# The last chunk of every second round of a graph kernel, fetched row by row by SyncE instead of by a GpSimd gather

### What does this kernel compute?

```python
def _gcn_layer(x, W, b):                    # twice, each followed by relu
    h = x @ W
    deg = segment_sum(ones, dst) + 2.0
    dinv = rsqrt(deg)
    agg = segment_sum(h[src] * (dinv[src] * dinv[dst])[:, None], dst)
    return agg + h * (2.0 * dinv * dinv)[:, None] + b

def _L1_gnn(x):
    x_l = x @ W_l.T + b_l
    agg = segment_sum(x_l[src], dst)
    return agg / maximum(deg_in, 1.0)[:, None] + x @ W_r.T

x = layernorm(x + _L0_gnn(x))               # _gcn_layer, relu, _gcn_layer, relu
x = layernorm(x + _L1_gnn(x))
```

### What does the change do?

Rounds are taken in pairs. In the second round of a pair the last chunk of the last slot is no longer gathered by GpSimd: SyncE reads the 128 row numbers into registers, 16 at a time, and issues 128 DMAs of one row of 2 KB each, into `tail[:, 1, :]`. The last chunk of the first round's last slot is still gathered by GpSimd, but into `tail[:, 0, :]`, with a semaphore of its own. TensorE reads one of the two halves, chosen by a register, and waits for both kinds of arrival in the last slot of each round. The row numbers of GpSimd are loaded once a round (`src_body`) instead of once a slot; the load of the first round's next numbers is issued by SyncE after row 80 of the 128, behind a wait for that round's gathers.

```diff
+TAIL_REGS = 16
-        src_slot = sb("src_slot", [P, SLOTS, CHUNKS], i32)
+        src_body = sb("src_body", [P, 2, SLOTS, CHUNKS], i32)
+        tail_numbers = sb("tail_numbers", [1, P], i32)
+        tail = sb("tail", [P, 2, D], fp32)
...
 # sync
+            number = [sp.alloc_register(f"sp_number{q}") for q in range(TAIL_REGS)]
             for layer in range(3):
...
                 with sp.Fori(0, passes) as r:
-                    with sp.Fori(0, BODIES) as i:
-                        n = sp.snap(base + r * BODIES + i + 1)
-                        for s in range(SLOTS):
-                            sp.wait_ge(gathered[s], n * (16 * CHUNKS))
-                            sp.dma_start(src_slot[:, s, :], src[:, bass.ds(i * BODY + BODY + s * CHUNKS, CHUNKS)])\
-                              .then_inc(src_loaded[s], 16)
+                    with sp.Fori(0, BODIES // 2) as i:
+                        n = sp.snap(base + r * (BODIES // 2) + i + 1)
+                        sp.wait_ge(tail_loaded, n * 16)
+                        stand_alone(sp)
+                        sp.wait_ge(split_free, n * (2 * SLOTS) - SLOTS)
+                        stand_alone(sp)
+                        for q in range(P):
+                            if q % TAIL_REGS == 0:
+                                sp.load(number, tail_numbers[0:1, q:q + TAIL_REGS])
+                            row = sp.snap(number[q % TAIL_REGS], min_val=0, max_val=n_nodes - 1)
+                            sp.dma_start(tail[q:q + 1, 1, :], table[layer][bass.ds(row, 1), :])\
+                              .then_inc(tail_fetched[layer], 16)
+                            if q == P // 2 + TAIL_REGS:
+                                sp.wait_ge(gathered[SLOTS - 1], n * (32 * (CHUNKS - 1)) - 16 * (CHUNKS - 1))
+                                sp.wait_ge(final_gathered, n * 16)
+                                sp.dma_start(src_body[:, 0, :, :], ...).then_inc(src_loaded[0], 16)
+                        sp.dma_start(tail_numbers[:, :], src_tail[bass.ds(i + 1, 1), :]).then_inc(tail_loaded, 16)
+                        sp.wait_ge(gathered[SLOTS - 1], n * (32 * (CHUNKS - 1)))
+                        sp.dma_start(src_body[:, 1, :, :], ...).then_inc(src_loaded[1], 16)
...
 # gpsimd
+                        for b in range(2):
+                            pool.wait_ge(src_loaded[b], p * 16 + 16)
+                            for s in range(SLOTS):
+                                pool.wait_ge(split_free, n * SLOTS + (b * SLOTS + s + 1))
+                                stand_alone(pool)
+                                for c in range(CHUNKS):
+                                    final = s == SLOTS - 1 and c == CHUNKS - 1
+                                    if final and b == 1:
+                                        continue
+                                    place = tail[:, 0, :] if final else rows[:, s, c * D:(c + 1) * D]
+                                    pool.indirect_dma_start(
+                                        place, None, table[layer],
+                                        bass.IndirectOffsetOnAxis(ap=src_body[:, b, s, c:c + 1], axis=0))\
+                                        .then_inc(final_gathered if final else gathered[s], 16)
...
 # tensor
+                    final = rows[:, s, (CHUNKS - 1) * D:] if s < SLOTS - 1 else tail[:, bass.ds(odd, 1), :]
...
-                            last = pe.matmul(to, hot, rows[:, s, c * D:(c + 1) * D], start=False, stop=False)
+                            from_rows = final if c == CHUNKS - 1 else rows[:, s, c * D:(c + 1) * D]
+                            last = pe.matmul(to, hot, from_rows, start=False, stop=False)
...
+                        pe.reg_alu(parity, i, 1, ALU.bitwise_and)
+                        odd = pe.snap(parity, min_val=0, max_val=1)
+                        pe.reg_alu(half, pe.snap(i + 1), 1, ALU.logical_shift_right)
+                        odds = pe.snap(half, min_val=0, max_val=BODIES // 2)
+                        pe.reg_alu(half2, pe.snap(i + 2), 1, ALU.logical_shift_right)
+                        evens = pe.snap(half2, min_val=1, max_val=BODIES // 2)
+                        fetched = pe.snap((r * (BODIES // 2) + odds + 1) * (16 * P))
+                        finals = pe.snap((passes * (layer * (BODIES // 2)) + r * (BODIES // 2) + evens) * 16)
...
+                            if s == SLOTS - 1:
+                                pe.wait_ge(tail_fetched[layer], fetched)
+                                stand_alone(pe)
+                                pe.wait_ge(final_gathered, finals)
+                                stand_alone(pe)
```

More of the change, by code:

```diff
@@ L26, with gnn_program @@
 SELF_LOOP_W = 2.0
-def gnn_program(nc, n_nodes, x, src, dst, dst_groups, w1, b1, w2, b2, wl, bl, wr, out):
+def gnn_program(nc, n_nodes, x, src, src_tail, dst, dst_groups, w1, b1, w2, b2, wl, bl, wr, out):
     fp32 = mybir.dt.float32
@@ L48, in gnn_program @@
     assert n_nodes % P and GROUPS > SLOTS
-    assert GROWS * HALVES == GROUPS and BODIES * SLOTS == GROUPS and TILES >= 6
+    assert GROWS * HALVES == GROUPS and BODIES * SLOTS == GROUPS and TILES >= 6 and BODIES % 2 == 0
     table = [nc.dram_tensor(f"table{n}", (ROWS, D), fp32, kind="Internal").ap() for n in range(3)]
@@ L184, in gnn_program @@
         table_stored = [sem(f"table_stored{n}") for n in range(4)]
-        src_loaded = [sem(f"src_loaded{s}") for s in range(SLOTS)]
+        src_loaded = [sem(f"src_loaded{b}") for b in range(2)]
+        tail_loaded = sem("tail_loaded")
+        tail_fetched = [sem(f"tail_fetched{n}") for n in range(3)]
+        final_gathered = sem("final_gathered")
         gathered = [sem(f"gathered{s}") for s in range(SLOTS)]
@@ L283, in _ @@
             sp.dma_start(dst_g[0:GROWS], dst_groups.rearrange("(a p) e -> p a e", p=GROWS)).then_inc(group_rows_loaded, 16)
-            for s in range(SLOTS):
-                sp.dma_start(src_slot[:, s, :], src[:, s * CHUNKS:(s + 1) * CHUNKS]).then_inc(src_loaded[s], 16)
+            for b in range(2):
+                sp.dma_start(src_body[:, b, :, :], src[:, b * BODY:(b + 1) * BODY].rearrange("p (s c) -> p s c", c=CHUNKS))\
+                  .then_inc(src_loaded[b], 16)
+            sp.dma_start(tail_numbers[:, :], src_tail[0:1, :]).then_inc(tail_loaded, 16)
             for row in (0, LOW_ROW):
@@ L314, in _ @@
             passes = passes_of(sp)
+            number = [sp.alloc_register(f"sp_number{q}") for q in range(TAIL_REGS)]
             for layer in range(3):
-                base = sp.snap(passes * (layer * BODIES))
+                sp.wait_ge(table_stored[layer], 16 * (len(pieces) if layer == 0 else TILES + RES))
+                base = sp.snap(passes * (layer * (BODIES // 2)))
                 with sp.Fori(0, passes) as r:
-                    with sp.Fori(0, BODIES) as i:
-                        n = sp.snap(base + r * BODIES + i + 1)
-                        for s in range(SLOTS):
-                            sp.wait_ge(gathered[s], n * (16 * CHUNKS))
-                            sp.dma_start(src_slot[:, s, :], src[:, bass.ds(i * BODY + BODY + s * CHUNKS, CHUNKS)])\
-                              .then_inc(src_loaded[s], 16)
@@ L326, in _ @@
-            for s in range(SLOTS):
-                sp.wait_ge(src_loaded[s], sp.snap(passes * (3 * BODIES * 16) + 16))
+                    with sp.Fori(0, BODIES // 2) as i:
[13 more added lines that the diff above has]
+                                sp.wait_ge(final_gathered, n * 16)
+                                sp.dma_start(src_body[:, 0, :, :], src[:, bass.ds(i * (2 * BODY) + 2 * BODY, BODY)]
+                                             .rearrange("p (s c) -> p s c", c=CHUNKS)).then_inc(src_loaded[0], 16)
+                        sp.dma_start(tail_numbers[:, :], src_tail[bass.ds(i + 1, 1), :]).then_inc(tail_loaded, 16)
+                        sp.wait_ge(gathered[SLOTS - 1], n * (32 * (CHUNKS - 1)))
+                        sp.dma_start(src_body[:, 1, :, :], src[:, bass.ds(i * (2 * BODY) + 3 * BODY, BODY)]
+                                     .rearrange("p (s c) -> p s c", c=CHUNKS)).then_inc(src_loaded[1], 16)
@@ L328, in _ @@
+            for b in range(2):
+                sp.wait_ge(src_loaded[b], sp.snap(passes * (3 * (BODIES // 2) * 16) + 16))
+            sp.wait_ge(tail_loaded, sp.snap(passes * (3 * (BODIES // 2) * 16) + 16))
             stand_alone(sp)
@@ L351, in _ @@
                 base = pool.snap(passes * (layer * BODIES))
+                pool_pairs = pool.snap(passes * (layer * (BODIES // 2)))
                 with pool.Fori(0, passes) as r:
[L353 to L364, removed]
+                    with pool.Fori(0, BODIES // 2) as i:
+                        n = pool.snap(base + (r * BODIES + i * 2))
+                        p = pool.snap(pool_pairs + (r * (BODIES // 2) + i))
+                        for b in range(2):
+                            pool.wait_ge(src_loaded[b], p * 16 + 16)
```

(12 more changed lines are left out.)

### What does the profiler show before the change?

How to read it: one execution, slowest core, us unless ns; L and a number is a source line. 1 busy time by engine, 2 the same in 40 slices (tenths; PEclk the granted TensorE clock), 3 DMA queues, 4 the chain that set the end, 5 groups by cost and what they waited for, 6 DMA issues and landing times.

```text
span 3398.6 us, 70103 instructions
## 1 busy us (share of the span) xinstructions
PE 3148.9 (93%) x9820; PEld 1694.5 (50%) x9821; DVE 1785.3 (53%) x5065; ACT 1657.9 (49%) x2513; POOL 2376.9 (70%) x2508
## 2 busy tenths in 40 slices
PE   8399999999999979999999989978999999999999
PEld 8244444444444435454445445534555555555554
DVE  8644444444444435555555555544555555555554
ACT  0144555555545434555545555534555555555554
POOL 0277777777777757777777777747777777777772
PEclk9999999999999989999999999989999999999999
DMA  4777777777777767888887888857777777777773
GB/s 162 278 226 234 235 235 235 235 235 236 235 234 236 226 189 238 245 256 249 249 248 243 248 248 249 250 187 222 230 236 235 231 238 231 232 229 232 227 222 110
DMA packets 357061, 783.24 MB, mean 230 GB/s; under 512 B 137457, under 2 KB 137586, under 8 KB 356296
## 3 DMA queue, kind: packets, MB, share of 16 engines
q0 software_dynamic: 199680, 654.47, 63.8%
q10 hardware_dynamic: 55824, 102.78, 8.6%
q1 hardware_dynamic: 100792, 19.61, 3.0%
HBM read 725.26 MB, written 51.38 MB: 229 GB/s over the span
## 4 chain that ended last, share of the span: by engine, by line
PE 49%; POOL 28%; issue 14%; DMA 4%; ACT 2%; ACTq 1%; DVE 1%; POOLq 1%; DVEq 0%; PEldq 0%
POOL rows L361 28%; PE agg_ps L916 20%; PE prod_ps L861 8%; PE agg_ps L913 6%; PE agg_ps L914 5%; PE prod_ps L865 5%; DMA rows<-table,src_slot 3%; PE turn_ps L833 2%; PE turn_ps L877 1%; ACT part_hi L509 1%; PE agg_ps L885 1%; PE turn_ps L875 1%; DMA table<-rows 1%; PE agg_ps L895 0%; ACT hi_ps L506 0%
## 5 line engine op out<-in xcount | busy, mean ns | idle before, releaser
L361 POOL DMA_INDIRECT rows<-table,src_slot x2496 | 2369.8, 949 | 964.3 <-issue 926.2
L506 ACT ACTIVATE hi_ps<-rows 128x512 fp32r<-128x512 f32 x1248 | 707.3, 593 | 1266.8 <-DMA rows<-table,src_slot 837.8
L916 PE MATMUL agg_ps<-rows,whole_hot 128*128 128x512 f32 x2496 | 1201.0, 604 | 0.0
L767 DVE TENSOR_TENSOR part_lo<-rows,hi_ps 128x512 fp32r<-128x512 f32 x1248 | 800.9, 681 | 640.0 <-ACT hi_ps L506 638.5
L913 PE MATMUL agg_ps<-part_hi,onehot 128*128 128x512 f32 x1248 | 661.0, 530 | 173.9 <-ACT part_hi L509 156.0
L916 PEld LDWEIGHTS agg_ps<-rows,whole_hot 128*128 128x128 f32 x2496 | 482.5, 193 | 368.6 <-issue 312.1
L509 ACT ACTIVATE part_hi<-rows 128x1024 fp32r<-128x1024 f32 x624 | 649.5, 1041 | 0.0
L761 DVE TENSOR_SCALAR onehot<-window,dst_rel 128x128 fp32r<-128x128 bf16 x1248 | 318.6, 307 | 602.6 <-issue 492.5
L914 PE MATMUL agg_ps<-part_lo,onehot 128*128 128x512 f32 x1248 | 499.9, 401 | 0.0
L913 PEld LDWEIGHTS agg_ps<-part_hi,onehot 128*128 128x128 f32 x1248 | 239.1, 192 | 407.1 <-issue 378.5
L761 DVE TENSOR_SCALAR whole_hot<-window,dst_rel 128x128 f32<-128x128 bf16 x1248 | 316.3, 304 | 0.0
(11 more groups left out here) (112 smaller groups left out, 1835.6 us busy)
## 6 DMA issues: line engine op xcount, KB each, us to landing
rows<-table,src_slot POOLq DMA_INDIRECT x2496, 3.8
mine<-table ACTq DMA_DIRECT2D x147, 256.0 KB, 4.4
table<-z ACTq DMA_DIRECT2D x98, 256.0 KB, 4.2
pair<-x_rows ACTq DMA_DIRECT2D x49, 256.0 KB
y_rows<-z ACTq DMA_DIRECT2D x49, 256.0 KB
src_slot<-src_cols SPq DMA_DIRECT2D x632, 2.0 KB, 3.2
rows<-x_rows SPq DMA_DIRECT2D x3, 2048.0 KB, 19.9
table<-rows ACTq DMA_DIRECT2D x3, 2048.0 KB, 15.6
```

The lines of the kernel that those rows point to most:

```text
L361: pool.indirect_dma_start(rows[:, s, c * D:(c + 1) * D], None, table[layer], bass.IndirectOffsetOnAxis(ap=src_slot[:, s, c:c + 1], axis=0))\
L506: act.activation(hi_ps[:, (s * PAIRED + c) % HI_BANKS, :], rows[:, s, c * D:(c + 1) * D], ACT.Copy).then_inc(hi_ps_made, 1)
L767: dve.tensor_tensor(part_lo[:, s % SPLIT, c * D:(c + 1) * D], rows[:, s, c * D:(c + 1) * D], hi_ps[:, (s * PAIRED + c) % HI_BANKS, :], ALU ...
L916: last = pe.matmul(to, hot, rows[:, s, c * D:(c + 1) * D], start=False, stop=False)
```

### How fast was the old version?

| | |
|---|---|
| median of 3 runs | 3402.6 us (3402.09 to 3404.52) |
| profiled execution, own time | 3400.64 us |
| its span | 3398.6 us |
| TensorE matmul busy | 3148.9 us (93%) |
| GpSimd busy | 2376.9 us (70%), nearly all in 2496 gathers of 949 ns |
| VectorE / ScalarE busy | 1785.3 us / 1657.9 us |
| DMA, GpSimd's gather queue | 199680 packets, 654.47 MB, 63.8% of 16 engines |
| DMA, SyncE's queue | 100792 packets, 19.61 MB, 3.0% of 16 engines |
| chain that ended last | PE 49%, POOL 28%, issue 14%, DMA 4% |

### What was predicted before the run?

The prediction took GpSimd's gathers to bound the first two layers and TensorE, narrowly, the third. It summed 3402.6 - 32.6 + 3 = 3373 us and expected 3372 us, between 3355 and 3394.

### What happened to the run time?

New time over old: 0.9917, so faster.

The changed kernel takes 3374.52 us (3371.44 to 3375.07, 4 runs) against 3402.35 us before on the same chip: 27.8 us less, a ratio of 0.9917 (95% interval 0.9905 to 0.9930). The forecast was 3372 us.

The account below looks back on a forecast made before the run.

Parts of the forecast that it names:

- 26 x 1.252 = 32.6: First two layers: 26 gathers fewer on GpSimd, 1.252 us each, take 32.6 us off the path that ends last.
- the interval of 1.252 us: GpSimd, between 1320 and 2200 us: 703 gathers in 880 us, one every 1.252 us, setting the first two layers' pace.
- no gain there: Third layer: 16.5 us come off GpSimd, but TensorE, busy 967 us of 970, keeps its work; nothing counted.
- The missing 16 us: Third layer: 13 x 1.273 = 16.5 us come off GpSimd, not counted as gain because TensorE keeps its work.
- one wait a round instead of eight: GpSimd's waits for row numbers: fewer waits buy nothing, as gaps of 0.3 us stand before every gather alike.
- 55 to 65 us for the 128 rows of a pair: SyncE's queue: 128 one-row transfers, perhaps 55 to 65 us with row numbers read into registers, fit a pair's 80 us.
- only 40 us of it: SyncE's queue: 128 one-row transfers at about 0.3 us, as at the start, are 40 us before register reads.
- The case that would have made the kernel slower: SyncE held 0.75 us a row: a pair lasts 96 us, TensorE waits, kernel about 4026 us; slower given 0.13.
- The term that was a little too small: TensorE, third layer: some 3 us against the change for added register work and waits.
- The forecast's own sum: Whole kernel: 3402.6 - 32.6 + 3 = 3373 us, with 3372 us named as expected.

### Why was the prediction right?

**What gave the time.** The first two layers last as long as GpSimd takes to issue their gathers, one every 1.252 us without a break, and the change takes 13 gathers off each. From first to last gather they went from 1043.1 and 1041.3 us to 1026.6 and 1025.7, together 32.1 us less, where 26 x 1.252 = 32.6 had been forecast. When the 39 gathers were given back to GpSimd, into a buffer that nobody reads and with everything else of the change kept, the kernel took 3405.5 us against 3402.1 before, and the two layers 1042.1 and 1042.0 us. So it is the number of GpSimd's gathers, and no other part of the change, that pays. The forecast had read the interval of 1.252 us in the second layer alone and taken the first to be like it; the first proved to be so.

The Trainium skill, "DMA: Bandwidth & Descriptors", section "SWDGE vs HWDGE vs iDMA", gives a reason why such a gather occupies GpSimd at all: a DMA issued from GpSimd has its descriptors computed by software there, one issued from SyncE has them from hardware. The trace agrees in so far as every gather shows GpSimd itself busy for 950 ns; it shows no descriptors, so the reason is not shown here. Issuing from SyncE is not free either: the instruction that issues one row takes it 225 ns (median).

**Why the third layer gave nothing.** The forecast counted no gain there, since TensorE was busy for 967 us of 970. That held: after the change the layer's gathers took 1061.8 us from first to last instead of 1058.3, although there were 13 fewer, GpSimd waited longer for TensorE (22.0 us instead of 10.5 in a stretch of 300 us), and TensorE did the same work, 2967 matmuls in 970 us instead of 2968. With the layer's second weight product left out, the change was worth 45.4 us instead of 27.8, and this layer went from 1042.5 to 1025.8 us of gathers. The missing 16 us were held back by TensorE alone.

**The loads of row numbers.** The forecast held that one wait a round instead of eight buys nothing, since the gap of 0.30 us stands before every gather alike. The gaps are still 0.30 us, and with the gathers given back the kernel was not faster than before although it kept these loads.

**SyncE's share.** The forecast was 55 to 65 us for the 128 rows of a pair, and that they fit into its 80 us. They took 63.9 us, 0.50 us a row on average. That they fit is what the forecast needed, and it held; that the figure came out so close is in part luck, since only 40 us of it were read from the trace and the share of the register work was a guess. The case that would have made the kernel slower, 0.75 us a row, was not met, but the margin is thin: of the 81 us of one pair in the first layer some 17 were left, of the shortest pair's 75 us about 10, and once TensorE waited 0.87 us for the last rows. At this cost a second gather in 64 could not go the same way, as it would need some 128 us a pair.

**The term that was a little too small.** For the added work on TensorE in the third layer 3 us had been put down, without rows to size it by; the layer took 5.1 us more from its first gather to the end. The trace shows weight loads that wait up to 1.53 us at the borders of rounds, 17 of them over 0.5 us between 2400 and 3300 us, where the kernel before has none. TensorE's sequencer, which prepares a round while the engine works on the one before, takes 1.12 us longer a round: 0.45 us for register work, 0.54 us for the two waits and 0.13 us for the last chunk, whose address comes from a register (differences of medians, rounded). With the change undone in the third layer alone these gaps were gone and 3.4 of the 5.1 us came back; the kernel took 3371.0 us, too close to 3374.5 for the times alone to tell them apart. With all gathers given back to GpSimd and the added work kept, the layer still took 5.9 us more than before. A further 1.4 us were lost ahead of the first gather; their cause is not shown. Sum of the trace: -32.1 + 5.1 + 1.4 + 0.3 at the borders of layers, together -25.4 us before rounding. The forecast's own sum came to 3373 us; it names 3372 without a term for the difference.

### What carries over to other kernels?

When one engine issues transfers back to back at a fixed interval, the price of one transfer is that interval (1.252 us here, not the 0.95 us for which the engine shows busy). Taking off one in 64 gave just that, layer by layer, where no other engine was full. Count the gain for each stage by its own limit: the same 39 gathers were worth 27.8 us with TensorE full in one of three stages and 45.4 us with TensorE relieved. A nearly idle queue can take over work that is slow on it (64 us for what GpSimd issues in 1.25 us) if it has a whole period ahead of the use. Register work and waits added to a full engine's loop are not free, though most of them is hidden: here 1.12 us more on the sequencer a round became 5.1 us over 26 rounds, about 0.2 us a round.

### What did the runs show of the hardware?

A gather of 128 rows shows GpSimd busy for 0.95 us, but its rows landed 3.8 us (median) after the issue in the kernel before. The Trainium skill, "Perfetto Trace Analysis", section "DMA Instruction — SWDGE (GPSIMD)", says that the profile's end of such an instruction is when the descriptors are written and not when the data have moved; these two numbers agree with it. A row whose number comes from a register costs SyncE 0.50 us on average, the loads of the numbers included, against 0.3 us between the fixed transfers of one row at the start; 225 ns of it are the issuing instruction itself. And TensorE's weight loads, of which none waited over 0.5 us from 2400 to 3300 us in the kernel before, wait for up to 1.53 us where a round's added register work and waits stand; the matmuls behind them stood idle for 2.7 us in all, against nothing before.
